# A ring of six PSUM banks for the scan inputs from block 14 on, and two zero products in place of five near the end

**Trace summary.** One profiled execution on the slowest core, in us unless ns is written; L12 is line 12 of the kernel. 1 busy time (PEld: TensorE's weight loads), 2 busy tenths in 40 slices (PEclk: granted clock), 3 DMA queues, 4 the chain that ended last, 5 costly groups with the idle time before them and its releaser, 6 DMA issues.

```text
span 113.6 us, 1976 instructions; the slowest of 8 cores (111.7 to 113.6 us)
## 1 busy us (share of the span) xinstructions
PE 101.8 (90%) x699; PEld 71.6 (63%) x699; DVE 78.1 (69%) x136; ACT 70.3 (62%) x179; POOL 65.3 (57%) x62
## 2 busy tenths in 40 slices
PE   5998999769899999999899999999999889999940
PEld 2376876455447666777675657676767677758730
DVE  0003176689996985699999998889888932679410
ACT  4000458979499998899995999998000013948510
POOL 8400940530299999796656999998989900400000
PEclk9999999999999999999999999999999999999997
DMA  3989930038500000288200000000000000000010
GB/s 97 207 217 263 202 71 24 19 117 324 220 6 0 0 6 5 54 180 339 85 6 3 0 0 0 0 6 0 0 0 0 0 6 0 3 3 0 0 40 22
DMA packets 3626, 7.16 MB, mean 63 GB/s; under 512 B 1552, under 2 KB 2483, under 8 KB 3360
## 3 DMA queue, kind: packets, MB, share of 16 engines
q1 hardware_dynamic: 3616, 7.04, 22.3%
HBM read 6.83 MB, written 0.20 MB: 62 GB/s over the span
## 4 chain that ended last, share of the span: by engine, by line
PE 70%; DVE 11%; ACT 6%; issue 5%; POOL 3%; DVEq 0%; POOLq 0%; ACTq 0%
PE ps L831 68%; DVE hs L670 6%; POOL hc L355 3%; ACT dA L408 2%; DVE dt L702 1%; ACT spl L417 1%; ACT spe L415 1%; DVE spr L695 1%; ACT spe L413 1%; PE ps L1134 1%; DVE zT L719 0%; DVE dtu L706 0%; POOL warm L295 0%; PE ps L1063 0%; DVE spr L774 0%
## 5 line engine op out<-in xcount | busy, mean ns | idle before, releaser
L670 DVE TENSOR_TENSOR_SCAN hs<-dA,ps 128x456 f32<-128x456 f32 x48 | 49.9, 1087 | 6.4 <-ACT dA L408 4.3
L355 POOL TENSOR_TENSOR hc<-hs,cbc 128x912 f32<-128x912 f32 (+1 forms) x26 | 46.5, 1801 | 6.7 <-DVE dtu L706 3.1
L408 ACT ACTIVATE dA<-dt,negA 128x226 f32<-128x226 f32 x96 | 37.3, 475 | 1.9 <-DVE dt L702 1.3
L831 PE MATMUL ps<-D,early 57*128 57x228 f32 x192 | 28.8, 394 | 2.1 <-DVE hs L670 1.1
L831 PE MATMUL ps<-c,hc 128*114 128x128 f32 x192 | 25.9, 278 | 0.7 <-POOL hc L355 0.7
L831 PEld LDWEIGHTS ps<-c,hc 128*114 128x114 f32 x192 | 20.4, 135 | 6.6 <-issue 4.0
L831 PEld LDWEIGHTS ps<-D,early 57*128 57x128 f32 x192 | 15.0, 185 | 11.4 <-issue 5.0
L831 PE MATMUL ps<-warm 128*128 128x128 bf16 (+1 forms) x57 | 11.1, 339 | 1.3 <-POOL warm L295 1.3
L341 POOL TENSOR_TENSOR D<-eye,bT 128x456 f32<-128x456 f32 x8 | 7.7, 967 | 7.9 <-DVE dtu L657 6.2
L831 PEld LDWEIGHTS ps<-warm 128*128 128x128 bf16 x57 | 4.6, 108 | 6.3 <-issue 4.7
L524 ACT ACTIVATE zs<-ps 128x342 f32<-128x342 f32 x1 | 0.5, 457 | 12.6 <-PE ps L1063 12.6
(11 more groups left out here) (164 smaller groups left out, 130.7 us busy)
## 6 DMA issues: line engine op xcount, KB each, us to landing
cbc<-c_rows SPq DMA_DIRECT2D x2, 1368.0 KB, 8.9
cbc<-c_rows SPq DMA_DIRECT2D x2, 456.0 KB, 5.0
early<-in_wtok SPq DMA_DIRECT2D x2, 288.0 KB, 4.8
win<-in_win SPq DMA_DIRECT2D x2, 288.0 KB, 7.6
wqk<-in_wqk SPq DMA_DIRECT2D x1, 312.0 KB
wout<-in_wout SPq DMA_DIRECT2D x1, 288.0 KB, 7.3
c<-in_c SPq DMA_DIRECT2D x1, 262.0 KB, 7.1
early<-in_pat SPq DMA_DIRECT2D x1, 216.0 KB, 2.9
```

Of the source, the lines that this page charges most:

```text
L355: gp.tensor_tensor(o.rearrange("p (b n t) -> p b n t", b=n, t=T), x.rearrange("p (b n t) -> p b n t", b=n, t=T), c, ALU.mult).then_inc(s[" ...
L408: ac.activation(dst[:, n, :, lo:hi], bt(dt[:, d, i, :])[:, :, lo:hi], ACT.Exp, scale=negA[:, d, i, q * STATES + n:q * STATES + n + 1]).the ...
L670: ve.tensor_tensor_scan(o, a, b_, 0.0, op0=ALU.mult, op1=ALU.add).then_inc(s["hs"], 1)
L831: return pe.matmul(o, w, x, start=start, stop=stop, **kw)
```

**Old kernel.**

| | us |
|---|---|
| median of the runs | 115.88 |
| profiled execution, its own time | 115.39 |
| span of the profiled execution, slowest core | 113.6 |
| PE busy (share of the span) | 101.8 (90%) |
| DVE busy | 78.1 (69%) |
| ACT busy | 70.3 (62%) |
| POOL busy | 65.3 (57%) |
| scans, 48 of them | 49.9, mean 1087 ns |
| products hs * C on POOL, 26 | 46.5, mean 1801 ns |

**Task.**

```python
h = concat([patchify(x) @ W with class token and positions, txt])   # (16, 114, 192)

# selective scan, both directions, 384 inner channels, 16 states
dA = exp(dt * A)
h_state = h_state * dA + dt * B * u            # along the tokens
y = sum over states of h_state * C             # then + u * D, * silu(z)
h = h + (y_forward + y_reverse) @ out_proj

# attention: three heads, causal, each weighted by a top-2 gate
att = softmax(mask(q @ k.T * scale))
h = h + concat(att @ v, weighted by the gate) @ Wp + bp
```

**Patch.** From block 14 on, unit k takes its inputs' bank from a ring of six (banks 0, 3, 1, 2, 4, 5) in place of four. The first inputs of block 14 wait for the last copy of turned values out of bank 5, and those of block m+1 behind it for the scans of block m-2 in place of m-1. Separately, `keep_warm(LAST_FILL, ...)` ahead of the transposed probabilities issues two zero products in place of five.

```diff
-LAST_FILL = 5
+WIDE_FROM = 14
+LAST_FILL = 2
...
         BU, TURN, PREP, Y = (0, 3, 1, 2), 4, 5, (6, 7)
+        BU6 = (0, 3, 1, 2, 4, 5)
...
         def bu(k, h=None):
 
-            x = bank(BU[k % 4], 128, UNIT)
+            x = bank(BU[k % 4] if k < 2 * WIDE_FROM else BU6[k % 6], 128, UNIT)
...
                     stay_warm(LOOP_FILL.get(m, 0))
-                    pe.wait_ge(s["hs"], 2 * m)
+                    if m + 1 < WIDE_FROM:
+                        pe.wait_ge(s["hs"], 2 * m)
+                    elif m + 1 == WIDE_FROM:
+                        pe.wait_ge(s["dTd"], DK)
+                    else:
+                        pe.wait_ge(s["hs"], 2 * (m - 1))
                 if m + 1 < BLOCKS:
                     inputs_first(m + 1)
```

**Forecast.** The prediction took three engines without slack to share the loop, its end hanging on GpSimd's weighted values. It summed 115.88 - 0.9 (ring) - 0.25 (zero products) = 114.7 us, likeliest between 114.0 and 115.6 us.

**After the run.** Change in run time: -0.86%.

The changed kernel takes 115.04 us (median of 5 runs, fastest 114.92) where the kernel before, on the same chip, takes 116.07 us. One of these five runs (120.66 us) and two of the kernel before (118.35 and 122.34 us) were slow ones (over 1.5% above the fastest of the same kernel), and the ratio goes by the others. It is 0.9914, with a 95% interval of 0.989 to 0.994: about 1.0 us, or 0.9%, faster. The forecast was 114.7 us, between 114.0 and 115.6; it started from 115.88 us and expected 1.15 us less.

The account below looks back on a forecast made before the run.

Parts of the forecast that it names:

- the wait for a bank: Loop from block 14: the four-bank handshake costs TensorE 0.26 us and VectorE 0.43 us once in two blocks; six banks remove it.
- VectorE's gaps: Loop from block 14: VectorE's 0.43 us waits for inputs go with six banks, but are not the gain.
- their idle time, 1.21 us: GpSimd between 64.92 and 89.94 us: idle for 0.19, 0.48 and 0.54 us, which can vanish at most.
- The quarter that the forecast held back: Loop: about a quarter of 1.21 us kept back for TensorE's waits for GpSimd and skip transposes at blocks 15 and 20.
- 0.9 us for the ring: Loop from block 14: gain expected from six banks in place of four.
- 0.25 us for the zero products: Kernel's end: gain reaching the output from two zero products in place of five ahead of the transposed probabilities.
- two blocks of scans (4.09 us): Loop from block 14: VectorE's two blocks of scans, GpSimd's two of weighting (3.97 us), one TensorE block about as long.
- lower bound of 114.0 us: Fast end of the likeliest range: all of GpSimd's idle time and the whole 0.5 us at the end are gained.
- upper one of 115.6 us: Slow end of the likeliest range: the wait only moves to GpSimd and the zero products give nothing.
- four microseconds at half the clock: Last products: TensorE's pause lowers its clock, they take up to twice as long, 118.3 us; over 2% slower had chance 0.03.
- the first transposes start up to 0.5 us earlier: Kernel's end: two zero products end near 104.66 us, first probabilities are ready at 104.81 us, five held TensorE to 105.40 us.
- bound by its own probabilities: Kernel's end: the second batch waits for its own probabilities, so less than 0.5 us reaches the output: 0.25 us.

**Why the prediction was right in its size, and which term was wrong.**

**The main cause.** From block 14 on, TensorE writes the scan inputs into six PSUM banks in turn instead of four, so it no longer waits for the previous block's scans before it makes the next block's inputs. With this alone, and the five zero products as before, the kernel took 115.16 us against 116.07 us (ratio 0.9913), the same ratio as the whole change (0.9914). Measured from a mark inside the profile (the start of GpSimd's spread of diagonals behind block 11), the last weighted product of the scan stage ended 25.47 us later in place of 26.45 us: 0.98 us, which is the whole difference of about 1.0 us.

**Where the forecast looked was right.** It said that the wait for a bank, 0.26 us on TensorE and 0.43 us on VectorE in two blocks, would go, and that VectorE's gaps are not the gain, because GpSimd's products run nearly without a pause and the end of the stage hangs on them. It allowed their idle time, 1.21 us, as the most that could come back and expected 0.9 us. Measured: VectorE's scans ended 1.42 us earlier, GpSimd's row 0.96 us earlier, the stage 0.98 us earlier. GpSimd's idle time fell from 1.21 to 0.40 us. The quarter that the forecast held back, for TensorE's waits and for the transposes of the skip terms (u * D), was a guess. GpSimd did keep two pauses of 0.20 us, but with the second set of these transposes left out both were still there, 0.21 us each, so those transposes were not the reason. There is luck in the total too, since the two errors of the sum partly cancelled: 0.9 us for the ring against about 1.0 us measured, and 0.25 us for the zero products against nothing.

**Figures of the forecast that don't follow from its terms.** It compared two blocks of scans (4.09 us) and of weighting (3.97 us) with one block of TensorE's work. After the change one block follows the other on TensorE every 1.99 us (additions at 67.16 and 69.15 us), so it is two blocks that are about as long. Its lower bound of 114.0 us should be 114.2 us (115.88 - 1.21 - 0.5), its upper one of 115.6 us has 0.28 us of gain that it takes from nowhere, and four microseconds at half the clock would end at 119.9 us and not at 118.3 us. The outcome hangs on none of these.

**That GpSimd is the cap was tested from two sides.** With the six transposes of the second skip term (0.82 us) left out of TensorE's queue, VectorE's remaining gap of 0.54 us vanished, and GpSimd's last product still began 23.84 us behind the mark, against 23.86 us. With the last two spreads of GpSimd (1.9 us) moved ahead of the stage, the stage got 0.90 us shorter, though the kernel as a whole got slower (115.56 us), because VectorE lost 1.26 us where the spreads now stood. ScalarE was also 0.5 us further ahead there, so the 0.90 us are not GpSimd's alone for certain. What the runs support is that GpSimd, the third engine in line, set the end of the stage and with it most of what a deeper ring between the first two was worth.

**Part of VectorE's gain was given back at its last product.** The scans ended 1.42 us earlier, but the product with C of the last unit, which VectorE does itself, took 1.07 us in place of 0.63 us. It used to begin when GpSimd was about to finish (VectorE's began at 89.82 us, GpSimd's last product ended at 89.94 us); now it starts at 88.62 us, while GpSimd's product of 88.08 us is still running. The forecast had not seen this. On the profiled core it cost nothing of its own: TensorE's last additions take GpSimd's unit first, waited for it until 89.26 us, and then ran for 1.14 us without a pause, as long as before (1.16 us). On two of the eight cores GpSimd's next instruction, a cast of 0.33 us, came ahead of VectorE's product too; that product took 1.29 us, lies on the chain of waits of core 2, and the stage gained 0.73 and 0.75 us on these two in place of 0.97 to 1.02 us.

**The term that was wrong: the zero products.** The forecast gave 0.25 us for two zero products in place of five ahead of the transposed probabilities, since "the first transposes start up to 0.5 us earlier". They gave nothing: with the zero products alone changed, the kernel took 115.95 us against 116.07 us (ratio 0.9987, interval 0.9961 to 1.0013), and from the first scaled probabilities to the last copies it was 4.54 us with five and 4.54 us with two. The step that failed has two parts. First, the first sample's transposes did start earlier, but by less than 0.5 us. Relative to the start of the first scaled probabilities, their weights began to load 0.74 us later before (105.03 - 104.29) and 0.57 us later after (104.09 - 103.52), and the transposes themselves began 0.95 us later before (105.24 us) and 0.57 us later after: 0.17 and 0.38 us. Second, and decisive, the path does not go through the first sample: TensorE works in order, the second sample's transposes stand next, and they wait for the second sample's probabilities in both kernels. The first sample's head start ends in a pause of TensorE. The chain of waits after shows the path, from the first scaled probabilities on (start, duration):

```profile
103.52 0.52 DVE prob L812
104.04 0.10 DVE rscl L818
104.13 0.02 issue
104.16 0.18 DVE rscl L819
104.33 0.02 issue
104.36 0.53 DVE prob L812
104.88 0.04 issue
104.93 0.51 PE ps L1141 x3
105.43 1.15 PE ps L833 x14
106.58 0.06 issue
106.64 1.79 PE ps L833 x16
```

It runs from VectorE's second probabilities straight into the second transposes, 0.05 us apart (104.36 + 0.52 to 104.93); before it was the same (105.12 + 0.52 to 105.69 us). In the kernel before the chain is traced through TensorE, and so through the zero products, because TensorE was busy all the way. That they stood on the chain did not give them a price: the second path, over VectorE, ended at the same time. The forecast saw the second batch ("bound by its own probabilities") and still priced a share of the first batch's head start into the output.

**The risk that did not come.** The forecast feared that TensorE's pause ahead of the transposes would lower its granted clock from 1.00. With two zero products the granted clock stays at 1.00 from 104 to 110 us on the profiled core, and the sixteen products of the last projection take 1.78 us against 1.77 us.

**What to carry to other kernels.**

A deeper ring between a producer and a consumer was worth here at most the idle time of the engine behind them (0.98 us of 1.21 us): add up the gaps of the engine whose row ends the stage, not those of the engine that waits for the ring. A filler in front of a batch is free when a later batch on the same in-order engine has its own, later wait; before a term for its removal goes into the sum, look at when the last operand of the last batch comes. And work moved into an engine's idle time has to be checked against what the other engines do in that time: here GpSimd was idle while VectorE made the very product that GpSimd's moved work then held up.

**What the runs showed of the hardware.**

Products of VectorE with both operands in SBUF and products of GpSimd do not run side by side; the one that starts second waits for most of the other. The small `dtu` product (dt * u) took 0.40 us alone. With GpSimd's spreads of diagonals moved ahead, it began at 58.50 us under a spread that ran from 58.16 to 59.28 us, took 1.04 us and ended at 59.54 us, 0.26 us behind the spread. The spread itself took 1.12 us in place of 0.96 us: it had begun while VectorE's product before (`dt`, 57.92 to 58.46 us) was still running. In the changed kernel GpSimd's last product began first (timeline, GpSimd, 88.5 to 89.4 us):

```profile
88.08 1.12 POOL L357 TENSOR_TENSOR hc<-hs,cbc 128x456 f32<-128x456 f32 x1
```

VectorE's of 88.62 us then took 1.07 us in place of 0.63 us and ended 0.49 us behind it. Without the second skip transposes the order was the other way round, VectorE's at 88.10 us and GpSimd's at 88.15 us (timeline, GpSimd, 88.5 to 89.4 us):

```profile
88.15 1.52 POOL L357 TENSOR_TENSOR hc<-hs,cbc 128x456 f32<-128x456 f32 x1
```

Then VectorE's took its 0.63 us and GpSimd's 1.52 us, against 1.12 us for the same product in the changed kernel. The scans, whose inputs come half from PSUM, are not touched: one of them took 1.09 us at 28.07 us of the kernel before, where GpSimd is idle, and 1.08 us at 86.13 us, beside GpSimd's products.

The Trainium skill, page "SBUF — State Buffer", section "SBUF: two separate sides", says that VectorE and GpSimd share one pair of ports under an exclusive lock, which a VectorE operation with two SBUF inputs needs against a GpSimd operation that reads SBUF, and that whichever starts first keeps it for its whole instruction. By that rule, the trace agrees in the order: both orders occur above, and each time it is the later one that is longer. In length the later one comes out a little below a full wait: it ended 0.26, 0.49 and 0.94 us behind the first, where the same products take 0.40, 0.63 and 1.07 us when they do not have to wait (GpSimd's by the kernel before, at 88.87 us).
